# Router logits from the first norm's turned rows; low halves, epsilon and row numbers moved; two bank sets from pair 46

## The diff under test

By linearity, the logits before the second norm's scale are x times centred router weights, plus the attention's output times the output weights times the same centred weights. So `router_c` is the router with its column mean taken out, and `wo_sb` gets 16 more columns, wo times `router_c`, made once in steps 5 and 6. For x the product is taken from `xn_t` (the first norm's turned rows) and multiplied by that norm's spread. The second norm's turning and its copy go. Two small additions of epsilon and the cast of the row numbers move from VectorE to GpSimd. VectorE's low halves (`qk_lo`) move from the end of a step to behind the maxima of the next. In the last stage two bank sets are used from pair 46 in place of 48.

```diff
-    TAIL0 = SPLIT // 2 - HELD + 2
+    TAIL0 = SPLIT // 2 - HELD
...
-        ps_wo = b6[:, 0:D]
+        ps_wo = b7[:, 0:D + E]
-        ps_xn = b7[:, 0:D].rearrange("p (c t) -> p c t", c=DC)
+        ps_xn = b6[:, 0:D].rearrange("p (c t) -> p c t", c=DC)
-        ps_rank = b7[:, 0:E]
-        ps_router = b7[:, E:2 * E]
+        ps_rank = b7[:, D + E:D + 2 * E]
+        ps_router = b6[:, 0:E]
...
 # GpSimd
-            def norm_pow(b, source, target, ready, free, done):
+            def norm_pow(b, source, target, ready, with_eps, free, done):
                 after(pool, ready, b)
+                g.tensor_scalar(source[b.slot][:], target[b.slot][:, 1:2], LN_EPS, None, ALU.add).then_inc(with_eps, 1)
                 after(pool, free, b.before(2))
+                after(pool, with_eps, b)
                 g.tensor_tensor(target[b.slot][:, 2:3], source[b.slot][:], minus_half[:],
                                 ALU.pow).then_inc(done, 1)
+            def spread(b):
+                after(pool, S["rstd1_done"], b)
+                after(pool, S["x_logits_kept"], b.before(8))
+                g.tensor_tensor(spread1[b.slot8][:], ve1[b.slot][:], mv1[b.slot][:, 2:3], ALU.mult
+                                ).then_inc(S["spread1_done"], 1)
...
 # GpSimd, in label(b)
+                after(pool, S["slotf_done"], b)
+                g.tensor_copy(slot_int[b.slot4][:], slot_all[...]).then_inc(S["slot_done"], 1)
...
 # GpSimd, in step(i), behind the first norm's power
+                    g.tensor_tensor(x_logits[a.slot8][:], x_logits[a.slot8][:], router_bias[:],
+                                    ALU.add).then_inc(S["x_logits_done"], 1)
+                    spread(n)
...
 # ScalarE
-                    copy(xn2_t[p.slot][:], ps_x2).then_inc(S["x2_kept"], 1)
...
+                    a.activation(x_logits[a_.slot8][:], ps_router, ACT.Identity, scale=spread1[a_.slot8][:, 0:1]
+                                 ).then_inc(S["x_logits_kept"], 1)
...
 # VectorE, in step(i), behind the maxima's parts
+                for job in projections_at(i.before(1)):
+                    v.scalar_tensor_tensor(qk_lo[kind][:], ...).then_inc(S["lo_done"], 1)
                 if w.exists():
-                    v.tensor_tensor(x1[w.slot][:], ps_wo, x_res[w.slot8][:], ALU.add).then_inc(S["x1_done"], 1)
+                    v.tensor_tensor(x1[w.slot][:], ps_wo[:, 0:D], x_res[w.slot8][:], ALU.add).then_inc(S["x1_done"], 1)
+                    after(dve, S["x_logits_done"], w)
+                    v.tensor_tensor(logits[w.slot][:], ps_wo[:, D:D + E], x_logits[w.slot8][:], ALU.add
+                                    ).then_inc(S["logits_done"], 1)
...
-                    with_eps(n, mv1, ve1, "mv1_done", "ve1_done", "rstd1_done")
-                    with_eps(w, mv2, ve2, "mv2_done", "ve2_done", "rstd2_done")
...
+                    after(dve, S["rstd2_done"], p)
-                    v.tensor_tensor(key[p.slot][:], ps_router, gate_bias[:], ALU.add).then_inc(S["biased_done"], 1)
+                    v.scalar_tensor_tensor(key[p.slot][:], logits[p.slot][:], mv2[p.slot][:, 2:3], gate_bias[:],
+                                           ALU.mult, ALU.add).then_inc(S["biased_done"], 1)
-                    v.tensor_copy(slot_int[k.slot4][:], slot_all[...]).then_inc(S["slot_done"], 1)
...
 # VectorE, at the end of step(i)
-                for job in projections_at(i):
-                    v.scalar_tensor_tensor(qk_lo[kind][:], ...).then_inc(S["lo_done"], 1)
...
 # TensorE, in steps 5 and 6 only
+            def turn_to_fold():
+                for d in range(DC):
+                    for c in range(DC):
+                        m = t_(b7[...], wo_sb[:, c, d * P:(d + 1) * P], ident[:])
+                for d in range(DC):
+                    m = t_(ps_s[:, 0, d * P:(d + 1) * P], attn_bias[:, d * P:(d + 1) * P], ident[:])
+            def fold():
+                for c in range(DC):
+                    for d in range(DC):
+                        mm(b7[:, c * E:(c + 1) * E], o_un[0][:, DC * d + c, :], router_c[:, d, :], d == 0, d == DC - 1)
...
 # TensorE, in step(i)
                     for c in range(DC):
                         m = mm(ps_wo, o_t[w.slot][:, c, :], wo_sb[:, c, :], c == 0, c == DC - 1)
...
-                    for c in range(DC):
-                        m = t.transpose(ps_x2[:, c, :], xn2[p.slot4][:, c * P:(c + 1) * P], ident[:])
-                    m.then_inc(S["x2_turned"], 1)
...
+                    after(pe, S["x1_done"], w)
+                    after(pe, S["logits_done"], w)
                     mm(ps_rank, earlier[:], chosen_bf[k.slot][:], True, False)
...
-                        m = mm(ps_router, xn2_t[p.slot][:, c, :], router_sb[:, c, :], c == 0, c == DC - 1)
+                        m = mm(ps_router, xn_t[quad_of(a).slot][:, c, a.slot4 * P:(a.slot4 + 1) * P], router_c[:, c, :],
+                               c == 0, c == DC - 1)
```

More of the change, by code:

```diff
@@ L135, in xattn_moe_kernel @@
     LEAD = 8
+    KNOWN = 6
     SLOTS = H // 2
@@ L192, in xattn_moe_kernel @@
         wv_sb = sb("wv_sb", [P, DC, D])
-        wo_sb = sb("wo_sb", [P, DC, D])
+        wo_sb = sb("wo_sb", [P, DC, D + E])
         router_sb = sb("router_sb", [P, DC, E])
+        router_c = sb("router_c", [P, DC, E])
+        router_bias = sb("router_bias", [P, E])
         gu_sb = sb("gu_sb", [P, DC, 2 * I])
@@ L257, in xattn_moe_kernel @@
         xn2 = [sb(f"xn2_{n}", [P, WIDE]) for n in range(4)]
-        xn2_t = two("xn2_t", [P, DC, P])
+        spread1 = [sb(f"spread1_{n}", [P, 1]) for n in range(8)]
+        x_logits = [sb(f"x_logits{n}", [P, E]) for n in range(8)]
+        logits = two("logits", [P, E])
         key = two("key", [P, E])
@@ L315, in xattn_moe_kernel @@
         ps_v = b5[:, 0:D]
-        ps_wo = b6[:, 0:D]
+        ps_wo = b7[:, 0:D + E]
         ps_ot = b6[:, D:2 * D].rearrange("p (c t) -> p c t", c=DC)
-        ps_xn = b7[:, 0:D].rearrange("p (c t) -> p c t", c=DC)
-        ps_x2 = b7[:, D:2 * D].rearrange("p (c t) -> p c t", c=DC)
-        ps_rank = b7[:, 0:E]
-        ps_router = b7[:, E:2 * E]
+        ps_xn = b6[:, 0:D].rearrange("p (c t) -> p c t", c=DC)
+        ps_rank = b7[:, D + E:D + 2 * E]
+        ps_router = b6[:, 0:E]
         ps_mt = ps_s[:, 3, :].bitcast(bf16)[:, 0:P]
@@ L343, in room_of @@
             return q.before(1) if q.number <= TAIL0 else q.before(2)
-        ps_count = b7[:, 2 * E:3 * E]
+        ps_count = b7[:, D + 3 * E:D + 4 * E]
         ps_rows = [b4[0:1, 0:TC[0] * P], b7[0:1, 0:TC[1] * P]]
@@ L365, in xattn_moe_kernel @@
             ot_made ot_kept wo_made x1_done stats2_done mv2_done ve2_done rstd2_done xn2_done
-            x2_turned x2_kept logits_made biased_done key_done topv_done topi_done expert_done
+            x_logits_made x_logits_kept x_logits_done spread1_done logits_done folded folding biased_done key_done topv_done topi_done expert_done
             chosen_done chosen_bf_done gate_exp norm_kept rank_made seen_done
@@ L426, in _ @@
             sp.dma_start(wv_sb[:], chunked(wv_t)).then_inc(wv_in, 16)
-            for dst, src in ((bv_col[:], wv_b), (wo_sb[:], chunked(wo_t)), (wo_b_row[:], wo_b), (gate_b_row[:], gate_b),
+            for dst, src in ((bv_col[:], wv_b), (wo_sb[:, :, 0:D], chunked(wo_t)), (wo_b_row[:], wo_b), (gate_b_row[:], gate_b),
                              (router_sb[:], chunked(gate_w))):
@@ L613, in label @@
                               ).then_inc(S["labelled"], 1)
-            norm_pow(Batch(0, 0, BATCHES), ve1, mv1, S["ve1_done"], S["xn_done"], S["rstd1_done"])
+                after(pool, S["slotf_done"], b)
+                for m in range(2):
+                    after(pool, sent[m], b.before(4), 16)
+                g.tensor_copy(slot_int[b.slot4][:], slot_all[:, bass.ds(b.number, 1), :].rearrange("p a b -> p (a b)")
+                              ).then_inc(S["slot_done"], 1)
+            norm_pow(Batch(0, 0, BATCHES, 8), ve1, mv1, S["mv1_done"], S["ve1_done"], S["xn_done"], S["rstd1_done"])
+            spread(Batch(0, 0, BATCHES, 8))
             for n in range(PARTS):
@@ L630, in step @@
                 n, r, w, k, q = i.before(-1), i.before(5), i.before(LEAD + 2), i.before(LEAD + 4), i.before(LEAD + 5)
+                a = i.before(KNOWN + 1)
                 for m in range(2):
@@ L645, in step @@
                 if n.exists():
-                    norm_pow(n, ve1, mv1, S["ve1_done"], S["xn_done"], S["rstd1_done"])
+                    norm_pow(n, ve1, mv1, S["mv1_done"], S["ve1_done"], S["xn_done"], S["rstd1_done"])
+                if a.exists():
+                    if a.number == 0:
+                        pool.wait_ge(S["folded"], 1)
+                    after(pool, S["x_logits_kept"], a)
+                    g.tensor_tensor(x_logits[a.slot8][:], x_logits[a.slot8][:], router_bias[:],
+                                    ALU.add).then_inc(S["x_logits_done"], 1)
+                if n.exists():
+                    spread(n)
                 if k.exists():
```

(111 more changed lines are left out.)

## The computation

```python
h = x + attention(layernorm(x), ctx, ctx)          # wq, wk, wv, wo and their biases
n = layernorm(h)
logits = sigmoid(n @ gate_w + gate_b)              # 16 columns: the router
values, experts = top_k(logits, 2)
values = values / values.sum()
out = h + n + shared_mlp(n) + sum_k values_k * expert_mlp[experts_k](n)
```

## The kernel as it stood

| | |
|---|---|
| time, median of 3 runs | 1785.09 us (1783.69 to 1785.68) |
| the profiled execution | 1782.87 us, span 1781.1 us |
| attention stage (about 0 to 1080 us) | 128 batches, some 8.06 us each from 300 to 900 us (107 TensorE instructions each) |
| busy from 600 to 900 us | PE 299.94, DVE 272.30, ACT 182.42, POOL 174.27 us of 300; granted clock 1.00 |
| the four matmuls of the output projection, 256 columns each, in one step | 1.13 us |
| 128x1 operations on POOL in one step | power 0.55 to 0.57 us, small copy 0.18 us |
| last stage: pairs with two bank sets | one begins every 3.12 us |

### Its profile

The page is one execution under the profiler, slowest core; times in us unless marked ns, Lnnn a source line. Parts: engine busy times, 40 slices in busy tenths (PEclk is TensorE's granted clock), DMA queues, the critical chain, the costliest instruction groups (busy, mean ns, idle before and its releaser), DMA issues.

```text
span 1781.1 us, 60533 instructions
## 1 busy us (share of the span) xinstructions
PE 1721.1 (97%) x18460; PEld 1326.9 (74%) x18460; DVE 1516.5 (85%) x6256; ACT 1089.7 (61%) x2658; POOL 895.5 (50%) x1608
## 2 busy tenths in 40 slices
PE   6899999999999999999999997999999999999988
PEld 3567666666666666666666665889999989999977
DVE  5789899998999999999999987777777778888878
ACT  2465666656565565666656653555555567777777
POOL 3255565555555555555555554756666552222310
PEclk9999999999999999999999999999999999999999
DMA  7766677777777777777676642545555568888878
GB/s 202 182 183 187 185 198 211 200 197 205 208 193 212 188 208 207 190 195 191 178 188 190 170 135 88 173 151 167 165 164 168 164 198 262 265 266 264 278 256 274
DMA packets 237541, 352.08 MB, mean 198 GB/s; under 512 B 32035, under 2 KB 187044, under 8 KB 229028
## 3 DMA queue, kind: packets, MB, share of 16 engines
q1 hardware_dynamic: 211108, 276.61, 56.2%
q0 software_dynamic: 26112, 71.60, 11.7%
HBM read 196.79 MB, written 151.29 MB: 195 GB/s over the span
## 4 chain that ended last, share of the span: by engine, by line
PE 86%; DVE 7%; issue 3%; DVEq 1%; DMA 1%; ACT 1%; POOL 0%; SPq 0%; POOLq 0%; ACTq 0%
PE b L1227 49%; PE ps_s L1227 23%; PE b L1307 3%; PE ps_s L1414 3%; PE b L1271 2%; DVE neg_max L867 2%; PE b L1293 1%; PE b L1445 1%; PE ps_s L1302 1%; PE b L1298 1%; DVEq L395 1%; DVE k_room L1172 1%; DVE xn_t L1165 1%; DMA q_room<-halves 1%; DVE v_room L1121 1%
## 5 line engine op out<-in xcount | busy, mean ns | idle before, releaser
L663 POOL DMA_INDIRECT expert_out<-probs,dest x288 | 282.4, 981 | 306.7 <-ACT probs L679 168.5
L587 POOL TENSOR_TENSOR mv<-ve,minus_half 128x1 f32<-128x1 f32 x256 | 142.7, 557 | 367.0 <-DVE ve L837 367.0
L1227 PE MATMUL ps_s<-xn_t,probs 128*128 128x128 f32 x2304 | 305.4, 276 | 4.6 <-DVE v_room L1121 4.6
L867 DVE TENSOR_REDUCE neg_max<-ps_s 128x8 f32<-128x1024 f32 x256 | 300.3, 1215 | 5.7 <-PE ps_s L1227 5.7
L601 POOL DMA_INDIRECT expert_in<-xn,slot_int x256 | 261.3, 1021 | 71.5 <-issue 70.7
L693 ACT ACTIVATE probs<-ps_s 128x1024 f32<-128x1024 f32 x256 | 248.1, 1021 | 70.8 <-PE ps_s L1227 70.8
L1227 PEld LDWEIGHTS ps_s<-xn_t,probs 128*128 128x128 f32 x2304 | 280.8, 192 | 4.9 <-issue 4.8
L1227 PE MATMUL b<-v_room,k_room 128*128 128x256 f32 x576 | 176.8, 389 | 6.1 <-DVE k_room L1172 2.4
L1118 DVE COPY probs<-eg_sb 128x512 f32 x288 | 126.4, 439 | 45.0 <-PE ps_s L1227 31.5
L762 ACT ACTIVATE xn_t<-ps_s 128x128 f32<-128x128 f32 x288 | 79.8, 277 | 133.9 <-PE ps_s L1227 133.9
L679 ACT ACTIVATE probs<-b 128x256 f32<-128x256 f32 x288 | 110.3, 383 | 78.4 <-PE b L1227 74.9
(11 more groups left out here) (176 smaller groups left out, 3907.2 us busy)
## 6 DMA issues: line engine op xcount, KB each, us to landing
x_all<-expert_in SPq DMA_DIRECT2D x288, 129.0 KB, 2.3
k_room<-halves SPq DMA_DIRECT2D x128, 256.0 KB, 4.2
q_room<-halves SPq DMA_DIRECT2D x128, 256.0 KB, 4.0
q_room<-expert_out SPq DMA_DIRECT2D x64, 512.0 KB, 5.3
halves<-qk_hi SPq DMA_DIRECT2D x192, 128.0 KB
x_all<-in_x SPq DMA_DIRECT2D x128, 128.0 KB, 3.8
c_t<-in_ctx_t SPq DMA_DIRECT2D x32, 512.0 KB, 5.0
halves<-qk_lo SPq DMA_DIRECT2D x128, 128.0 KB
```

The source lines that it names most:

```text
L587: g.tensor_tensor(target[b.slot][:, 2:3], source[b.slot][:], minus_half[:], ALU.pow).then_inc(done, 1)
L663: g.indirect_dma_start(ys_dram[:, :], bass.IndirectOffsetOnAxis(ap=dest[four_of(d).slot4][:, d.slot4:d.slot4 + 1], axis=0), ye[d.slot8], N ...
L867: v.tensor_reduce(neg_max[s.slot][:, pair:pair + 2, :], ps_s[:, pair:pair + 2, :].rearrange("p r (c t) -> p r c t", c=HC), axis=AX.X, op=A ...
L1227: return t.matmul(dst, left, right, start=first, stop=last, skip_group_check=shared)
```

## Expected

TensorE was taken to set the attention's pace, waiting once a step for VectorE's maxima. From 1785 us, 20 for shorter steps and 2 in the last stage came off, 2 for folding went on: 1765; predicted 1766, 1756 to 1780 in 8 of 10.

## On the chip

Slower: a run takes 3.5% more time than it did.

The kernel became slower: 1846.30 us (median of 4 runs, 1845.88 to 1847.55) against 1784.39 us (1783.02 to 1785.68). The ratio is 1.0348, with a 95% interval of 1.0336 to 1.0361. The profiled execution has a span of 1844.6 us.

What follows compares the result with a forecast made beforehand.

Steps and rivals of the forecast that it cites:

- has room for five more: In the attention, GpSimd, busy 174 us of 300, was said to have room for five more small operations.
- VectorE was to gain 0.5 us: VectorE loses three small operations a step, about 0.5 us with surroundings, leaving room for low halves ahead of the output addition.
- 0.17 us earlier: In each attention step the maxima, with the low halves behind them, were to begin some 0.17 us earlier.
- The route to a slower kernel that the prediction named: VectorE waits 0.5 us more for GpSimd at each norm, its step passes 8.06 us, about 1797 us; slower: chance 0.09.
- The step fell by 0.10 us, not 0.17: Each attention step was to be shortened by about 0.17 us; over 120 full steps, 20 us.
- The two pairs with a second bank set: In the last stage pairs 46 and 47 were to go from 4.11 us to 3.12 us apart, saving 2 us.
- Folding the weights: Making the folded weights was to cost 1 to 2 us while the pipeline fills.
- The length of a step: An attention step was taken as some 8.06 us, with TensorE setting the pace.

## Afterwards

### Why the prediction was wrong

The prediction was 1766 us for the change, 1756 to 1780, with 0.83 for faster; it took 1846.3 us, 62 us more than before.

**The main cause** is a collision that the prediction did not look for. GpSimd's residual addition, 128x256 in SBUF and 0.69 us long, holds up VectorE's small casts and its subtraction, whose operands all lie in SBUF: one that begins while the addition runs ends 0.03 to 0.05 us behind it in the timelines. In the kernel before, the addition lay 1.83 us after the scores, beneath the 2.35 us of maxima, which read PSUM and are not held. In the changed kernel it lies 3.21 us after them, on the subtraction that makes the maxima's low parts: 0.64 us in the mean in place of 0.18, with TensorE waiting behind it. That is 0.46 of the 0.55 us by which a step became longer, 8.78 us in place of 8.23. The other 0.09 us are those of the cast ahead of the subtraction, 0.27 us in place of 0.18, which in most steps began beside the end of a scatter (GpSimd issues two a step, indirect DMAs that send rows to the experts); what lengthens it is not shown. With that one addition moved between the two scatters, and all else in its order, both were back at 0.18 us and the kernel took 1781.2 us against 1785.1 us. Moved ahead of both scatters, the addition met the cast of the expert numbers, which comes ahead of the maxima, and the kernel took 1841.5 us: that cast took 0.64 us in the mean in place of 0.16, while the maxima's cast and subtraction were back at 0.17 to 0.18. So it is not the lateness of the addition that costs but what lies beside it.

The Trainium skill (SBUF — State Buffer, section "SBUF: two separate sides") describes such a thing as an exclusive lock: VectorE and GpSimd share a pair of ports, and of a GpSimd operation and a VectorE operation that runs in a mode with both ports, or has two SBUF inputs while GpSimd's reads SBUF, the one that starts first has the pair for its whole length and the other waits. The traces agree for the subtraction: it ended 0.04 us behind the addition, and where it had begun first, in the kernel before with the addition held back, it kept its 0.18 us. That the casts run in such a mode is not shown by any run here beyond their being held in the same way.

**What brought it there**: GpSimd works in the order of its list, which starts a step with the first norm's moments from VectorE. The low halves ahead of the moments make these late, and two additions of epsilon, the logits' addition, the spread and the row numbers make the list longer. With the low halves put back alone the addition began 2.65 us after the scores and the kernel took 1809.5 us; with epsilon and row numbers put back on VectorE alone, 2.61 us and 1799.4 us. Neither alone brought it out of the way: in both it lay on the cast of the maxima.

**The step that failed** is the one that said GpSimd "has room for five more": it weighed 174 us of busy time against 300 and asked neither when each later entry of the list would run nor what VectorE would be doing then.

**A second term was mis-sized.** VectorE was to gain 0.5 us from losing epsilon and the row numbers. Its waits for GpSimd's powers grew from 0.24 to 0.67 us a step, which gives most of that back and keeps VectorE's list the longest chain, so the maxima began 0.63 us after the scores, as before, and not 0.17 us earlier. The route to a slower kernel that the prediction named, waits of 0.5 us more for each of two norms and 1797 us, was real but not what made the loss: with the addition between the scatters and these waits kept, the kernel was at 1781.2 us, and with epsilon and row numbers back on VectorE as well, which takes the longer waits away, at 1770.6 us.

**What held.** With the addition between the scatters, and epsilon and row numbers back on VectorE, the maxima began 0.44 us after the scores, 0.19 us earlier than before, as forecast. The step fell by 0.10 us, not 0.17: in 38 of 73 steps the cast of the maxima was still lengthened, beside the second scatter, and these took 8.21 us; the other 35 took 8.04 us, 0.19 us less than before. The two pairs with a second bank set gave 2.0 us. Folding the weights was put at 1 to 2 us: the sixth step's subtraction began at 86.4 us in the kernel before and at 88.5 us in the changed one, so the cost of the whole start was about 2 us. The length of a step was put at 8.06 us and is 8.23; this changes no term of the sum, but VectorE had 0.17 us a step more room than the route to 1797 us reckoned with.

### What to carry to other kernels

Before work is moved to GpSimd, follow its list for one step and write beside each longer operation on SBUF what VectorE does at that time: in these runs maxima from PSUM were a safe cover, casts and a subtraction within SBUF were not. A move that changes the start of an in-order list moves everything behind it, so an engine with 40% idle time can still cost more than it takes over. Where VectorE's list closes the loop of a step, a small operation sent to GpSimd costs the wait for its answer: here VectorE's waits grew by 0.43 us a step with two additions of epsilon and the row numbers moved, some 0.2 us for each norm, where an addition of epsilon had taken VectorE 0.14 us.

### What the runs showed that was not expected

A cast of two columns, 0.17 us by itself, took 0.69 us beside a GpSimd addition that had begun 0.12 us earlier, while an addition with one operand in PSUM kept its 0.42 us. A scatter that GpSimd was issuing went with longer casts too, 0.34 us in place of 0.17, in that kernel only for casts that began in its second half. The place of one 0.69 us addition in the list of GpSimd, which was busy 198 us of 300 in the attention, moved the whole kernel by 65 us.
